# Layer 0's experts: half of the outputs scaled on ScalarE and summed on GpSimd, with straight code

### Which function is being tuned?

```python
def _moe(x, wg, w1, b1, w2, b2):
    ...
    h = jnp.einsum('ecd,edf->ecf', disp, w1) + b1[:, None, :]
    y = (jnp.einsum('ecf,efd->ecd', h, w2) + b2[:, None, :]).reshape(E * cap, D)
    out = jnp.where(keep[:, None], gate_val[:, None] * y[jnp.minimum(slot, E * cap - 1)], 0.0)
    return out.reshape(L, N, D)
y1 = _ln(x + _mha(x, in_proj_w, in_proj_b, out_proj_w, out_proj_b), ln1_g, ln1_b)
y2 = _ln(y1 + _moe(y1, wg, w1, b1, w2, b2), ln2_g, ln2_b)
...
x = x + jnp.tanh(g_ffn[0]) * _L0_ffn_ref(...)
```

### What was edited?

Experts 0 to 3 stay with VectorE, which now starts each accumulator from a `late` tile. Experts 4 to 7 are scaled by ScalarE from PSUM into SBUF, and GpSimd adds the four, and y1, into `late`. The bias is split into three bf16 rows, which a second matmul with three rows of ones adds to both PSUM banks of each tile; the transposed weights, the identity matmul and the copy of the weights are gone. The PSUM banks form a ring of four tiles. The LayerNorm's end is written as two VectorE operations a tile (subtract mean and multiply by the gain, then multiply by rstd and add x plus shift), and GpSimd makes x plus shift ahead. All loops are unrolled.

```diff
 @block.gpsimd
+    def move_x(g):
+        reuse(pool, x2_done, (g - 1) * G)
+        pool.tensor_tensor(x_plus[:, g % 2], x_all[:, g * G:(g + 1) * G, :],
+                           ln_b[:, :].unsqueeze(1).to_broadcast([P, G, D]), ALU.add).then_inc(x_moved, 1)
+    def add_late(n):
+        pool.wait_ge(scaled_done, (n + 1) * HALF)
+        reuse(pool, late_done, n)
+        pool.tensor_tensor(pair_sum[:, :, :], scaled[:, n % 2, 0:2], scaled[:, n % 2, 2:4], ALU.add)\
+            .then_inc(summed, 1)
+        pool.wait_ge(summed, 2 * n + 1)
+        reuse(pool, used, used_after(n - 4, 0) if n >= 4 else 0)
+        pool.tensor_tensor(late[:, n % 4], pair_sum[:, 0], pair_sum[:, 1], ALU.add).then_inc(summed, 1)
+        pool.wait_ge(summed, 2 * n + 2)
+        pool.tensor_tensor(late[:, n % 4], late[:, n % 4], y1_all[:, n, :], ALU.add).then_inc(late_done, 1)
+    for g in range(GROUPS + 1):
+        if g < GROUPS:
+            add_late(g * G)
+            add_late(g * G + 1)
+        if g:
+            ln.pool_rstd(pool, g - 1)
+        if g < GROUPS:
+            add_late(g * G + 2)
+            add_late(g * G + 3)
+            move_x(g)
-    def affine_part(i, h):
-        pool.wait_ge(normed_done, i * G + G)
-        pool.tensor_tensor(normed[:, h], normed[:, h], row(ln_g), ALU.mult).then_inc(gained, 1)
-        pool.wait_ge(gained, i + 1)
-        pool.tensor_tensor(normed[:, h], normed[:, h], row(ln_b), ALU.add).then_inc(moved, 1)
...
 @block.tensor
+    for n in range(TILES):
+        ...
+        for half in range(2):
+            out = bank[n % 4 * 2 + half][:, :]
+            if n >= 4 and half == 0:
+                pe.wait_ge(used, used_after(n - 4, HALF - 1))
+            if n >= 4 and half == 1:
+                pe.wait_ge(scaled_done, (n - 3) * HALF)
+            pe.matmul(out, tile, w12[:, half * HALF:(half + 1) * HALF, :].rearrange("p e d -> p (e d)"),
+                      start=True, stop=False)
+            if n == 0 and half == 0:
+                pe.wait_ge(b_in, 3 * DMA)
+                pe.wait_ge(ones_set, 1)
+            pe.matmul(out, ones[:, :], b_rows[:, half * HALF * D:(half + 1) * HALF * D],
+                      start=False, stop=True).then_inc(made, 1)
...
 @block.scalar
+    for n in range(TILES):
+        act.wait_ge(made, 2 * n + 2)
+        reuse(act, summed, 2 * (n - 2) + 1)
+        for k in range(HALF):
+            act.activation(scaled[:, n % 2, k], bank[n % 4 * 2 + 1][:, k * D:(k + 1) * D], ACT.Identity,
+                           scale=weight[:, n, HALF + k:HALF + k + 1]).then_inc(scaled_done, 1)
...
 @block.vector
+    def accumulate(p, experts):
+        for e in experts:
+            for n in (2 * p, 2 * p + 1):
+                g, t = divmod(n, G)
+                if e == 0:
+                    v.wait_ge(made, 2 * n + 1)
+                    v.wait_ge(late_done, n + 1)
+                else:
+                    v.wait_ge(used, used_after(n, e - 1))
+                v.scalar_tensor_tensor(
+                    out=acc[:, g % 2, t, :], in0=bank[n % 4 * 2][:, e * D:(e + 1) * D],
+                    scalar=weight[:, n, e:e + 1], in1=late[:, n % 4] if e == 0 else acc[:, g % 2, t, :],
+                    op0=ALU.mult, op1=ALU.add).then_inc(used, 1)
+    def add_to_x(g):
+        v.wait_ge(ln.var_done, (g + 1) * G)
+        for t in range(G):
+            v.scalar_tensor_tensor(out=gained[:, t, :], in0=acc[:, g % 2, t, :], scalar=ln.mv[:, t, 0:1],
+                                   in1=ln_g[:, :], op0=ALU.subtract, op1=ALU.mult).then_inc(gained_done, 1)
+        v.wait_ge(ln.rstd_done, g + 1)
+        v.wait_ge(x_moved, g + 1)
+        for t in range(G):
+            v.wait_ge(gained_done, g * G + t + 1)
+            v.scalar_tensor_tensor(out=x_all[:, g * G + t, :], in0=gained[:, t, :],
+                                   scalar=ln.rstd[:, t:t + 1], in1=x_plus[:, g % 2, t, :],
+                                   op0=ALU.mult, op1=ALU.add).then_inc(x2_done, 1)
+    for g in range(GROUPS + 1):
+        if g < GROUPS:
+            accumulate(2 * g, range(0, 2))
+        if g:
+            stats(g - 1)
+        if g < GROUPS:
+            accumulate(2 * g, range(2, HALF))
+            accumulate(2 * g + 1, range(0, 2))
+        if g:
+            add_to_x(g - 1)
+        if g < GROUPS:
+            accumulate(2 * g + 1, range(2, HALF))
```

More of the change, by code:

```diff
@@ L785, in l0_experts @@
 def l0_experts(chip, y1_all, weight, w12, b12):
-    nc, dram, x_all, bank, ident = chip.nc, chip.dram, chip.x_all, chip.bank, chip.ident
-    E = L0_E
+    nc, dram, x_all, bank = chip.nc, chip.dram, chip.x_all, chip.bank
+    E, HALF = L0_E, L0_E // 2
     with Phase(chip, "l0moe") as ph:
@@ L796, in l0_experts @@
         y1_t = ph.sb("y1_t", [P, 2, N])
-        w_now, w_t = ph.sb("w_now", [P, 2, G, E]), ph.sb("w_t", [E, N])
-        acc, normed = ph.sb("acc", [P, 2, G, D]), ph.sb("normed", [P, 2, G, D])
-        w_in, affine = ph.sem("w_in"), ph.sem("affine")
+        parts, rest = ph.sb("parts", [E, 3, D], BF16), ph.sb("rest", [E, 2, D])
+        b_rows, ones = ph.sb("b_rows", [3, E * D], BF16), ph.sb("ones", [3, P], BF16)
+        scaled, pair_sum, late = ph.sb("scaled", [P, 2, HALF, D]), ph.sb("pair_sum", [P, 2, D]), ph.sb("late", [P, 4, D])
+        acc, gained, x_plus = ph.sb("acc", [P, 2, G, D]), ph.sb("gained", [P, G, D]), ph.sb("x_plus", [P, 2, G, D])
+        w_in, affine, ones_set = ph.sem("w_in"), ph.sem("affine"), ph.sem("ones")
         y_in, stored = [ph.sem("y_in0"), ph.sem("y_in1")], [ph.sem("stored0"), ph.sem("stored1")]
-        w_now_done, w_turned, w_t_done, biased = (ph.sem("w_now"), ph.sem("w_turned"), ph.sem("w_t"), ph.sem("biased"))
-        started, made, used = ph.sem("started"), ph.sem("made"), ph.sem("used")
-        normed_done, gained, moved, x2_done = ph.sem("normed"), ph.sem("gained"), ph.sem("moved"), ph.sem("x2")
+        split, b_in = ph.sem("split"), ph.sem("b_in")
+        made, scaled_done, summed, late_done = ph.sem("made"), ph.sem("scaled"), ph.sem("summed"), ph.sem("late")
+        used, x_moved, gained_done, x2_done = ph.sem("used"), ph.sem("x_moved"), ph.sem("gained"), ph.sem("x2")
         y1_t_dram = dram["y1_t"].rearrange("p (g n) -> p g n", g=GROUPS)
@@ L806, in l0_experts, with used_after @@
         tanh_g = chip.tanh_g[:, 4:5]
-        row = lambda ap: ap[:, :].unsqueeze(1).to_broadcast([P, G, D])
+        STATS = 3
+        def used_after(n, e):
+            return n // 2 * 2 * HALF + 2 * e + n % 2 + 1
         with nc.Block() as block:
@@ L813, in _ @@
                     sp.dma_start(dst[:, :], dram[name]).then_inc(w_in, DMA)
[L815 to L825, removed]
@@ L826, in _ @@
-                over_lagging(lambda i, h: None, main, sp, 4)
+                for g in range(2):
+                    sp.dma_start(y1_t[:, g], y1_t_dram[:, g, :]).then_inc(y_in[g], DMA)
+                sp.wait_ge(split, 5)
+                for k in range(3):
+                    sp.dma_start(b_rows[k:k + 1, :].rearrange("a (e d) -> a e d", e=E), parts[:, k, :]).then_inc(b_in, DMA)
+                for g in range(2, GROUPS + STATS):
+                    if g < GROUPS:
+                        sp.wait_ge(made, (g - 1) * 2 * G)
+                        sp.dma_start(y1_t[:, g % 2], y1_t_dram[:, g, :]).then_inc(y_in[g % 2], DMA)
+                    if g >= STATS:
+                        k = g - STATS
+                        sp.wait_ge(x2_done, (k + 1) * G)
+                        sp.dma_start(x2_dram[:, k * G:(k + 1) * G, :], x_all[:, k * G:(k + 1) * G, :])\
+                            .then_inc(stored[k % 2], DMA)
@@ L827, in _ @@
                 for h in range(2):
-                    sp.wait_ge(stored[h], loads(GROUPS - 2 + h, h))
+                    sp.wait_ge(stored[h], GROUPS // 2 * DMA)
             @block.gpsimd
             def _(pool):
+                pool.memset(ones[:, :], 1.0).then_inc(ones_set, 1)
                 pool.wait_ge(affine, 2)
-                def affine_part(i, h):
-                    pool.wait_ge(normed_done, i * G + G)
-                    pool.tensor_tensor(normed[:, h], normed[:, h], row(ln_g), ALU.mult).then_inc(gained, 1)
-                    pool.wait_ge(gained, i + 1)
-                    pool.tensor_tensor(normed[:, h], normed[:, h], row(ln_b), ALU.add).then_inc(moved, 1)
@@ L865, in experts @@
-                def experts(i, h, pair):
-                    for half in range(2):
[L868 to L884, removed]
+                for n in range(TILES):
+                    g, t = divmod(n, G)
+                    if t == 0:
+                        pe.wait_ge(y_in[g % 2], (g // 2 + 1) * DMA)
+                    tile = y1_t[:, g % 2, t * P:(t + 1) * P]
+                    for half in range(2):
+                        out = bank[n % 4 * 2 + half][:, :]
[10 more added lines that the diff above has]
+                                  start=False, stop=True).then_inc(made, 1)
@@ L886, in _ @@
             @block.scalar
             def _(act):
```

(45 more changed lines are left out.)

### What did one profiled run look like?

How to read it: one execution, slowest core, us unless ns; L and a number is a source line. 1 busy time by engine, 2 the same in 40 slices (tenths; PEclk the granted TensorE clock), 3 DMA queues, 4 the chain that set the end, 5 groups by cost and what they waited for, 6 DMA issues and landing times. The chain is left out here.

```text
span 3226.3 us, 64003 instructions
## 1 busy us (share of the span) xinstructions
PE 2496.4 (77%) x21238; PEld 1959.5 (61%) x21238; DVE 1977.1 (61%) x6283; ACT 1400.0 (43%) x2573; POOL 1236.7 (38%) x1285
## 2 busy tenths in 40 slices
PE   3587778858789999999688788359974778787866
PEld 0355444447677778887556555249972555566755
DVE  6477658867667777667568766410013665673578
ACT  1466600012255666665466554123422544464422
POOL 2355513211054455555401433633324444434711
PEclk9988889968889999999889987579986877897988
DMA  4200001132100000000100000112221100100001
GB/s 142 98 27 29 20 23 40 41 109 69 34 1 1 1 1 1 1 1 1 57 29 15 30 30 21 36 55 69 73 69 37 29 25 28 29 10 10 0 25 33
DMA packets 126024, 108.83 MB, mean 34 GB/s; under 512 B 15548, under 2 KB 105942, under 8 KB 124888
## 3 DMA queue, kind: packets, MB, share of 16 engines
q1 hardware_dynamic: 106840, 80.58, 8.1%
q0 software_dynamic: 8192, 16.79, 1.7%
q10 hardware_dynamic: 10752, 8.39, 0.8%
HBM read 70.59 MB, written 35.13 MB: 33 GB/s over the span
## 5 line engine op out<-in xcount | busy, mean ns | idle before, releaser
L1318 POOL TENSOR_TENSOR l1ffn_hid<-l1ffn_act 128x512 f32<-128x512 f32 x256 | 330.3, 1293 | 342.0 <-ACT l1ffn_act L1459 318.1
L1600 DVE SCALAR_TENSOR_TENSOR l1ffn_acc<-bank,l1ffn_w,l1ffn_acc 128x128 f32<-128x128 f32 x960 | 269.2, 343 | 150.1 <-PE bank L1403 142.8
L1403 PEld LDWEIGHTS bank<-l_w_ahead,l1ffn_hid 128*128 128x128 f32 x2048 | 265.2, 191 | 68.6 <-issue 49.9
L1403 PE MATMUL bank<-l_w_ahead,l1ffn_hid 128*128 128x128 f32 x2048 | 271.7, 276 | 37.9 <-DVE l1ffn_acc L1600 37.5
L1456 ACT ACTIVATE l1ffn_act<-scores,l1ffn_b 128x512 f32<-128x512 f32 x256 | 176.1, 688 | 203.7 <-PE scores L214 203.5
L2231 ACT ACTIVATE l_probs_t<-bank 128x512 f32<-128x512 f32 x256 | 141.5, 596 | 141.1 <-PE bank L229 123.1
L2299 DVE TENSOR_REDUCE l_top<-scores 128x16 f32<-128x1024 f32 x128 | 155.2, 1213 | 71.9 <-PE scores L2130 57.6
L2159 PE MATMUL bank<-l_v_blocks,l_probs_t 128*64 128x18 f32 x4096 | 158.1, 221 | 22.8 <-issue 21.5
L212 PE MATMUL scores<-l1ffn_z_high,l1ffn_w_high 128*128 128x512 f32 x384 | 173.5, 452 | 0.0
L229 PEld LDWEIGHTS bank<-ident,l_probs 128*128 128x128 f32 x1024 | 139.8, 162 | 54.0 <-issue 36.5
L2676 DVE COPY l2ffn_y<-bank 128x512 f32<-128x512 f32 x34 | 23.5, 692 | 242.5 <-PE bank L2581 242.5
(11 more groups left out here) (435 smaller groups left out, 6494.9 us busy)
## 6 DMA issues: line engine op xcount, KB each, us to landing
l2ffn_xs<-scratch_l_in SPq DMA_DIRECT2D x136, 64.0 KB, 1.8
scratch_l_out<-l2ffn_y SPq DMA_DIRECT2D x34, 256.0 KB, 2.3
x_all<-scratch_x SPq DMA_DIRECT2D x32, 256.0 KB, 3.1
l_ctx_t<-in_ctx_t SPq DMA_DIRECT2D x32, 256.0 KB
l_w_ahead<-in_l_w SPq DMA_DIRECT2D x3, 2048.0 KB, 12.9
x_all<-in_x SPq DMA_DIRECT2D x16, 256.0 KB, 2.9
l0mix_ctx<-in_ctx SPq DMA_DIRECT2D x16, 256.0 KB, 3.2
scratch_x<-l0mix_x_out ACTq DMA_DIRECT2D x16, 256.0 KB, 2.3
```

The costliest lines, as they stand in the source:

```text
L1318: pool.tensor_tensor(hid[:, e % K], act1[:, e % K], act3[:, e % K], ALU.mult)\
L1403: mm = pe.matmul(bank[5 + k][:, t * D:(t + 1) * D], hid[:, e % K, t * P:(t + 1) * P], w2[:, e, :], start=True, stop=True)
L1600: mm = v.scalar_tensor_tensor(out=acc[:, t, :], in0=y, scalar=w[:, h, t, e:e + 1], in1=before, op0=ALU.mult, op1=ALU.add)
```

### How long did it take before?

| | us |
|---|---|
| median of three runs | 3230.31 |
| the profiled execution's own time | 3228.02 |
| its span in the profile | 3226.3 |
| VectorE busy, whole span | 1977.1 (61%) |
| TensorE busy, whole span | 2496.4 (77%) |
| GpSimd busy, whole span | 1236.7 (38%) |
| ScalarE busy, whole span | 1400.0 (43%) |
| 100 us inside the stage (450 to 550): TensorE, VectorE, ScalarE, GpSimd busy | 90.16, 83.11, 9.47, 24.48 |
| granted TensorE clock in the same 100 us | 0.95 |

### Did it help?

Slower: a run takes 1.9% more time than it did.

| | before | after |
|---|---|---|
| median, us | 3224.4 (10 runs) | 3288.0 (9 runs) |
| ratio to before, 95% interval | | 1.019 (1.0171 to 1.021) |
| profiled execution's own time, us | 3228.02 | 3283.34 |
| its span, us | 3226.3 | 3281.6 |
| stage: first DMA issue to last write of x, us | 440.60 to 664.49: 223.9 | 437.63 to 723.12: 285.5 |

The kernel became 1.9% slower; the two medians are 63.6 us apart. In the two profiled executions the touched stage alone became 61.6 us longer, and the whole span 55.3 us, so nothing outside the stage has to be explained.

The account below looks back on a forecast made before the run. The prediction took a GpSimd-VectorE cycle as the bound: 10.1 + 2.5 = 12.6 us a group instead of 12.8. With shorter ends, the stage ends near 653 instead of 664.5, 11 to 12 us less: 3218 us, range 3190 to 3250.

Parts of the forecast that it names:

- GpSimd becomes the pacer: Layer 0's experts, after the change: GpSimd's sums 7.45 us, rstd 1.35 and x plus bias 1.27 make 10.1 us a group.
- the prediction's cycle: Layer 0's experts: GpSimd's 10.1 us a group plus 2.5 us waiting for VectorE's sum use, accumulations and statistics, 12.6 us.
- TensorE 8.5 to 9: Layer 0's experts: TensorE's work in us per group of four tiles after the change, with biases and residual taken from it.
- The ends: Stage's start and finish: no transposed weights before the first expert, and a tail of about 4 us instead of 8.5.
- first late sum: Layer 0's experts: GpSimd's first sum at 452.5 us, from which fifteen cycles lead to a stage end near 653.
- GpSimd's prices: GpSimd's sums in layer 0's experts: about 0.48 us for 128 columns and 0.74 us for 256, interpolated.
- GpSimd's sums stretched by 30%: Layer 0's experts: VectorE's SBUF operations slow GpSimd's sums, cycle about 15 us, time 3254 us; slower by over 1%: 0.11.

### Why was the prediction wrong?

The prediction was 3218 us with a range of 3190 to 3250; measured were 3288.0 us, 1.9% slower than before (ratio 1.0171 to 1.021).

**The main cause.** In the changed kernel VectorE does `add_to_x` of the group before between the first and the last accumulations of a group's second pair of tiles. For 3.7 us in most groups, and 2.2 to 4.3 us in all, it holds the PSUM banks that TensorE needs for the next group's second pair. TensorE stops for it, 1.7 to 3.1 us in thirteen groups and 4.9 us in one. Behind one stop of 3.08 us, to take an example, the granted clock is 0.55 for the next 9.4 us. The two tiles, ScalarE's scaling, GpSimd's sums and VectorE's first use of them follow one another before the next `add_to_x` can start. A group takes 17.3 us on average instead of 12.8. Putting `add_to_x` behind the last accumulations, and nothing else, brought the kernel from a ratio of 1.019 to 0.9988. Filling TensorE's stop with useless matmuls, at the same order, brought it to 1.0042 with the clock at 1.00. So all of the loss against the kernel before hangs on the order, and some three quarters of it come through the clock (1.9% to 0.4%).

**The step that failed** is "GpSimd becomes the pacer ... This makes a cycle with VectorE ... 12.6 us". It said that a group's time is set by GpSimd, which sums, waits for VectorE's statistics of the group before and then makes their power -1/2 (the rstd), and that this comes to 12.6 us. The prediction looked for one cycle, found a real one, and took it for the longest. It never priced the loop through the PSUM ring: `add_to_x`, bank given back, two tiles on TensorE, ScalarE, GpSimd, VectorE. At full clock this loop is 14.1 us (measured with the stop filled), so it was longer than 12.6 us from the start. Making the rstd one tile later, which opens the prediction's cycle, changed nothing in the changed kernel (a ratio of 1.0186). With `add_to_x` moved, the cycle is what is left: a group is 12.9 or 13.2 us in most cases, and 11.5 us once the rstd is later as well.

**TensorE's turn was priced too low.** "TensorE 8.5 to 9" us a group, that is some 2.2 us a tile, was 11.0 us at full clock: a half tile takes 1.37 us, of which the float32 matmul is 0.86 (two pieces of 0.43 us in the kernel before), so the bf16 matmul with three rows, which adds the biases, costs 0.5 us. The prediction said that the change takes the biases from TensorE; they stay there as this matmul, 8 times a group, 4 us in all. With it left out the ratio was 1.0074, so it carries up to 1.2% of the 1.9%; the parts overlap, since they shorten the same loop.

**The clock was not thought of.** It was 0.97 in the kernel before over 460 to 640 us, where TensorE's stops were 1.4 us each, and the prediction names no change of it. It fell to 0.78. The Trainium skill's page "TensorE: Matmul & The Clock Gate", section "HAM oscillation — how this bites in real kernels", describes a kernel in which every wait for data puts TensorE back to half clock, so that each burst of matmuls starts slow. The trace agrees: 1.00 before and in the stop of 3.08 us, 0.55 behind it, and 0.50 to 0.82 over the 9.4 us behind the stops of the other groups.

**The ends gained less than forecast.** Of the 11 to 12 us forecast for the stage, 3 were fifteen cycles of 12.6 instead of 12.8 us; the rest were to come from the ends. The tail behind the last accumulation did shrink from 8.5 to 4.0 us. The front did not: TensorE's first expert matmul came 4.0 us after the stage's first issue instead of 10.5, but VectorE's first accumulation came after 12.4 us in both kernels, since it now waits for a tile at half clock (5.1 us), ScalarE and GpSimd first. And the last group was priced too low: from its first late sum to the end of the stage the forecast has 11.5 us (653 less 452.5 and fifteen cycles), and it took 25.8 us (697.30 to 723.12). With `add_to_x` moved alone it was still 19.7 us, as this group too has its sums, its wait for the statistics and VectorE's last accumulations ahead of the tail. Against the forecast, the fifteen steps from group to group took 60 us more (249.2 for 189), and the last group 14 us more.

**What held.** GpSimd's prices, which the prediction interpolated between 4 and 512 columns, were close: 0.48 and 0.74 us forecast for 128 and 256 columns, 0.46 and 0.75 measured. The way to a slower kernel that the prediction named, GpSimd's sums stretched by 30% (3254 us, and 3270 us with more in the cycle), didn't happen: their means are 458, 455 and 751 ns. The conflict fell on VectorE instead: the eight operations of `add_to_x` took 2.3 us in the last group, with no sums beside them, and 3.7 us beside the sums in most groups. That adds to the loop, some 1.4 us a turn by this difference, but no run removed the conflict alone, so its share of the loss stays open.

### What carries over to other kernels?

When work is split over four engines with a ring of buffers, write down every closed loop, above all the one through the buffers: from the instruction that gives a buffer back, through each engine that has to work on it, to the point where the first engine meets it again, with everything that this engine does in between. Work that gives nothing back should stand behind the instruction that frees a buffer, not ahead of it; two statements in the other order were worth 2% of the whole program here. And where a change makes TensorE stand still for longer in each turn (here 1.7 to 3.1 us, after 1.4 us before), look at what it costs if its next microseconds run at half clock, or keep it busy.

### What did the runs show of the hardware?

- Useless work on TensorE made the changed kernel 1.5% faster: three more float32 matmuls of 512 columns a group (2.6 us) took the granted clock from 0.78 to 1.00 and a group from 17.3 to 14.1 us.
- Half clock can outlast the stop by far: after a stop of 3.08 us TensorE was at a granted clock of 0.55 for 9.4 us in which it was busy for 9.34 us, and after one of 3.09 us at 0.52 for 12.3 us in which it was busy throughout (599.3 to 611.6).
- Short stops can be followed by half clock too: with `add_to_x` moved alone, TensorE stopped for 1.20 us, began again at 507.46, and ran at 0.53 from 508.8 to 516.1. Behind a stop of 1.22 us in another group of the same kernel it stayed at 1.00 (528.45 to 541.37).
- A bf16 matmul of 512 columns with only 3 rows, between float32 matmuls, cost 0.5 us at full clock (a half tile took 1.37 us with it and 0.86 us without) and 0.8 us at half clock (2.54 and 1.7 us).
- VectorE's operations with two inputs in SBUF were slowed by GpSimd more than GpSimd by them: four of 128 columns took 1.14 us while GpSimd was making its small 4-column operations, and 2.29 us beside its sums, where a sum of 256 columns went from 0.72 to 0.78 and 0.84 us. The accumulations, with one input in PSUM, kept their 0.34 us. The Trainium skill's page "SBUF — State Buffer", section "Who interferes with whom", states that a VectorE instruction with two SBUF inputs contends with a GpSimd instruction that reads SBUF; the trace agrees, by the 2.29 us.
